# A recommendation network on one core: four tiles' last gathers go to ScalarE's queue, and the last tile's Gram matrix is built in two parts

## The diff under test

GpSimd leaves the last column to row copies in 13 tiles instead of 9. Four of them, tiles 3, 6, 10 and 13, have their 512 rows issued by ScalarE's queue: 40 in tile 0, then 12, 16 and 12 in each tile at three places between ScalarE's other work. SyncE's nine tiles are now 2, 4, 5, 7, 9, 11, 12, 14 and 15.

In the last tile the slot copies of the last group are shared between VectorE and ScalarE. The Gram products of the slots' upper half (c = 2, 3) are done with 64 stationary rows, 32 products in two parts into other banks, and their diagonal blocks are moved by VectorE and ScalarE to the banks where the turn reads them; the lower half keeps its 64 products. The picked pairs are transposed into three banks, copied and multiplied chunk by chunk, with the chunk as the outer loop. The last upper stage of batch 4 and its result are moved behind the pair products and the first hidden layer.

The hunk that declares the semaphores is left out.

```diff
--- before.py
+++ after.py
@@ -15,9 +15,12 @@
 P = 128
 
 GROUPS = [(0, 4), (4, 8), (8, 12), (12, 13)]
-SP_TILES = [2, 4, 5, 7, 8, 10, 12, 13, 15]
-ROW_TILES = SP_TILES
+SP_TILES = [2, 4, 5, 7, 9, 11, 12, 14, 15]
+ACT_TILES = [3, 6, 10, 13]
+ROW_TILES = SP_TILES + ACT_TILES
 SP_ROWS = 32
+ACT_FIRST = 40
+ACT_ROWS = (12, 16, 12,)
 BATCHES = [(0, 4), (4, 8), (8, 12), (12, 14), (14, 15), (15, 16)]
 LAST = BATCHES[-1][0]
 LAST_GROUPS = [(0, 4), (4, 8), (8, 10), (10, 12), (12, 13)]
...
@@ -214,6 +221,23 @@
 
         def last_ps(s):
             return l1_ps[0][:] if s == 1 else tr_ps[:, 0 if s == 2 else 1, :]
+
+        def two_ps(h, part):
+
+            return ((tr_ps[:, 1, :], gram_ps[:, 3, :]), (l1_ps[0][:], tr_ps[:, 0, :]))[h][part]
+
+        def two_move(h, part, q):
+
+            rows_q = slice(q * QUAD, (q + 1) * QUAD)
+            n = HALF // 2
+            src = two_ps(h, part)[rows_q, 0:n * 2 * SLOTS].rearrange("p (j c g) -> p j c g", c=2, g=SLOTS)[:, :, q - 2, :]
+            dst = gram_ps[rows_q, h, part * n * QUAD:(part + 1) * n * QUAD].rearrange(
+                "p (j g) -> p j g", g=QUAD)[:, :, 0:SLOTS]
+            return dst, src
+
+        def last_turned(c):
+
+            return (tr_ps[0:PR, 0, 0:P], tr_ps[0:PR, 1, 0:P], l1_ps[0][0:PR, 0:P])[c]
 
         def upper_cols(b):
             return (BATCHES[b][1] - BATCHES[b][0]) * P
@@ -348,8 +372,24 @@
                 nc.vector.tensor_scalar(h2[:, 1, 0:n], upper_ps(b, 1)[:, 0:n], bias_sb[:, OB2 + 1:OB2 + 2], 0.0,
                                         ALU.add, ALU.max).then_inc(upper_out, 1)
 
+            def last_group_slots(n):
+                a, b = groups(LAST)[n]
+                dve.wait_ge(transposed, LAST * NG + n + 1)
+                src = tr_ps[0:D, n % 2, 0:(b - a) * P].rearrange("p (k c h j) -> p h j c k", k=b - a, h=2, j=HALF)
+                for h in range(2):
+                    last = nc.vector.tensor_copy(slots[LAST % 2][h * D:(h + 1) * D, :, :, a:b], src[:, h])
+                last.then_inc(slots_dve, 1)
+
+            def move_twos():
+                for part in range(2):
+                    dve.wait_ge(last_two, 2 * part + 2)
+                    for h in range(2):
+                        last = nc.vector.tensor_copy(*two_move(h, part, 3))
+                last.then_inc(last_moved, 1)
+
             def turn_last_gram():
                 dve.wait_ge(gram_done, 2 * LAST + 1)
+                dve.wait_ge(last_moved, 2)
                 src = gram_ps[:, 0:2, :].rearrange("p k (j g) -> p g (k j)", g=QUAD)[:, 0:SLOTS, :]
                 nc.vector.transpose(gram_b[LAST % 2][:, 0:SLOTS, :], src).then_inc(gram_turned, 1)
 
@@ -364,7 +404,11 @@
                 src = bass.AP(tensor=flat.tensor, offset=flat.offset + QUAD + n * (QUAD + 1),
                               ap=[flat.ap[0], [QUAD + 1, SLOTS - n], [QUAD, NDELTA]])
                 nc.vector.tensor_copy(pairs_b[LAST % 2][:, n * NDELTA:NPAIR].rearrange("p (s d) -> p s d", d=NDELTA),
-                                      src).then_inc(last_picked, 1)
+                                      src).then_inc(last_high, 1)
+
+            def last_pairs_copy(c):
+                dve.wait_ge(pairs_turned, LAST + 1 + c)
+                nc.vector.tensor_copy(pairs[LAST % 2][:, c, :], last_turned(c)).then_inc(last_pairs_in[c], 1)
 
             def last_hidden2():
                 dve.wait_ge(last_l2, 2)
@@ -398,11 +442,14 @@
             hidden2(4)
             evac_features(15, 3)
             group_slots(15, 3)
-            group_slots(15, 4)
+            last_group_slots(4)
+            dve.wait_ge(slots_act, 2 * LAST + 3)
             evac_features(15, 4)
+            move_twos()
             turn_last_gram()
             pick_high_pairs()
-            pairs_copy(15)
+            last_pairs_copy(0)
+            last_pairs_copy(2)
             last_hidden2()
 
         @block.scalar
@@ -493,6 +540,20 @@
                     last = nc.scalar.copy(slots[t % 2][h * D:(h + 1) * D, :, :, NF], src[:, h])
                 last.then_inc(dense_slot, 1)
 
+            def fetch_rows(t, part):
+
+                first = ACT_FIRST + (t - 1) * sum(ACT_ROWS) + sum(ACT_ROWS[:part]) if t else 0
+                end = min(first + (ACT_ROWS[part] if t else ACT_FIRST), P * len(ACT_TILES))
+                while first < end:
+                    i, p = divmod(first, P)
+                    n = min(end - first, P - p, 32)
+                    r = row_numbers(mybir.EngineType.Activation, (len(SP_TILES) + i) * P + p, n)
+                    for k in range(n):
+                        act.dma_start(row_pair[p + k:p + k + 1, len(SP_TILES) + i, D:2 * D].bitcast(U8),
+                                      table_bytes[:, bass.ds(r[k], ROW_BYTES)]).then_inc(
+                                          row_gathered[len(SP_TILES) + i], 16)
+                    first += n
+
             def upper_act(b, s):
                 if s == 0:
                     hidden2(b)
@@ -501,6 +562,21 @@
                 elif s == 3:
                     result(b)
 
+            def last_group_slots(n):
+                a, b = groups(LAST)[n]
+                act.wait_ge(transposed, LAST * NG + n + 1)
+                src = tr_ps[D:2 * D, n % 2, 0:(b - a) * P].rearrange("p (k c h j) -> p h j c k", k=b - a, h=2, j=HALF)
+                for h in range(2):
+                    last = nc.scalar.copy(slots[LAST % 2][h * D:(h + 1) * D, :, :, NP + a:NP + b], src[:, h])
+                last.then_inc(slots_act, 1)
+
+            def move_twos():
+                for part in range(2):
+                    act.wait_ge(last_two, 2 * part + 2)
+                    for h in range(2):
+                        last = nc.scalar.copy(*two_move(h, part, 2))
+                last.then_inc(last_moved, 1)
+
             def pick_low_pairs():
                 act.wait_ge(gram_turned, LAST + 1)
                 flat = gram_b[LAST % 2][:].rearrange("p g f -> p (g f)")
@@ -508,7 +584,11 @@
                 src = bass.AP(tensor=flat.tensor, offset=flat.offset + QUAD,
                               ap=[flat.ap[0], [QUAD + 1, n], [QUAD, NDELTA]])
                 nc.scalar.copy(pairs_b[LAST % 2][:, 0:n * NDELTA].rearrange("p (s d) -> p s d", d=NDELTA),
-                               src).then_inc(last_picked, 1)
+                               src).then_inc(last_low, 1)
+
+            def last_pairs_copy(c):
+                act.wait_ge(pairs_turned, LAST + 1 + c)
+                nc.scalar.copy(pairs[LAST % 2][:, c, :], last_turned(c)).then_inc(last_pairs_in[c], 1)
 
             def last_hidden1(part):
                 m = slice(2 * part, 2 * part + 2)
@@ -541,16 +621,22 @@
                 group_slots(t, 0)
                 if t >= 1:
                     pick_pairs(t - 1)
+                    fetch_rows(t, 0)
                     hidden1(t - 1)
                 dense_slots(t)
                 if t == 0:
                     act.dma_start(w2_sb[:], ow2.rearrange("(k p) n -> p k n", p=P)).then_inc(w234_in, 16)
                     act.dma_start(w3_sb[:], ow3.rearrange("(k p) n -> p k n", p=P)).then_inc(w234_in, 16)
                     act.dma_start(w4_sb[:], ow4).then_inc(w234_in, 16)
+                if t == 0:
+                    act.wait_ge(row_step, 4)
+                fetch_rows(t, 1)
                 for stage in mid_stages(t):
                     upper_act(*stage)
                 evac_features(t, 2)
                 group_slots(t, 2)
+                if t >= 1:
+                    fetch_rows(t, 2)
             gram_copies(14, 0)
             hidden3(3)
             gram_copies(14, 1)
@@ -564,10 +650,13 @@
             evac_features(15, 2)
             group_slots(15, 2)
             hidden3(4)
-            result(4)
+            last_group_slots(4)
+            move_twos()
             pick_low_pairs()
+            last_pairs_copy(1)
             last_hidden1(0)
             last_hidden1(1)
+            result(4)
             last_hidden2()
             last_hidden3()
             last_result()
@@ -622,11 +711,7 @@
 
             def turn_pairs(t, evacuated):
                 pe.wait_ge(slots_act, evacuated)
-                if t == LAST:
-                    pe.wait_ge(feat_dve, 2 * LAST + 3)
-                    pe.wait_ge(last_picked, 2)
-                else:
-                    pe.wait_ge(pairs_picked, t + 1)
+                pe.wait_ge(pairs_picked, t + 1)
                 for c in range(PC):
                     mm = nc.tensor.transpose(tr_ps[0:PR, 0, c * P:(c + 1) * P],
                                              pairs_b[t % 2][:, c * PR:(c + 1) * PR], ident_sb[:])
@@ -710,14 +795,39 @@
                     nc.tensor.matmul(upper_ps(b, s)[0:1, 0:n], w4_sb[:], h3[:, 0:n], start=True, stop=True).then_inc(l4_done, 1)
 
             def last_gram():
+                pe.wait_ge(slots_act, 2 * LAST + 3)
                 pe.wait_ge(slots_dve, 2 * LAST + 3)
+                n = HALF // 2
+                for part in range(2):
```

(44 more changed lines are left out.)

## What the kernel has to compute

```python
h = relu(dense @ dw1 + db1)
dense_emb = relu(h @ dw2 + db2)
sparse_emb = emb_tables[f_ids, sparse_idx]                # 2048 x 26 x 64, float32
emb = concatenate([dense_emb[:, None, :], sparse_emb], axis=1)
inter = einsum('bfd,bgd->bfg', emb, emb)
iu0, iu1 = triu_indices(27, k=1)
pairs = inter[:, iu0, iu1]
z = concatenate([emb.reshape(B, -1), pairs], axis=1)      # 27 * 64 + 351
z = relu(z @ ow1 + ob1)                                   # 512
z = relu(z @ ow2 + ob2)                                   # 256
z = relu(z @ ow3 + ob3)                                   # 128
return z @ ow4 + ob4                                      # 1
```

## Where the time went without the edit

| what | value |
| --- | --- |
| time, median of 3 runs | 536.05 us |
| the profiled execution's own time | 536.3 us |
| its span in the profile | 534.5 us |
| TensorE matmul busy | 437.0 us (82%), 2,326 instructions |
| VectorE busy | 151.5 us (28%), 296 instructions |
| ScalarE busy | 147.9 us (28%), 327 instructions |
| GpSimd busy | 384.8 us (72%), 411 instructions |
| chain that ended last | GpSimd 67%, issue 24%, TensorE 5%, DMA 2%, VectorE 1% |
| granted clock of TensorE | 0.949 of full speed |
| from the last gather in the chain (issued at 511.19 us) to the end of the last activation | 21.8 us |

### One profiled run, no edit

How to read it: one execution, slowest core, us unless ns; L and a number is a source line. 1 busy time by engine, 2 the same in 40 slices (tenths; PEclk the granted TensorE clock), 3 DMA queues, 4 the chain that set the end, 5 groups by cost and what they waited for, 6 DMA issues and landing times.

```text
span 534.5 us, 8511 instructions
## 1 busy us (share of the span) xinstructions
PE 437.0 (82%) x2326; PEld 233.1 (44%) x2326; DVE 151.5 (28%) x296; ACT 147.9 (28%) x327; POOL 384.8 (72%) x411
## 2 busy tenths in 40 slices
PE   0698888586797989779696998979689699989976
PEld 0134444253353535345352544435344254546675
DVE  2002343232141333213232141433214133322422
ACT  0331423130231423124141231324023141413411
POOL 5777777777777777777777777777777777777730
PEclk9999999799797999979899898989979899999999
DMA  8553323233232323333233332323323233332310
GB/s 274 101 95 27 30 28 29 28 27 28 27 29 27 29 26 29 27 27 28 28 28 27 27 29 27 28 29 27 28 26 29 27 29 28 28 27 27 27 17 1
DMA packets 19220, 19.56 MB, mean 37 GB/s; under 512 B 9528, under 2 KB 10564, under 8 KB 19161
## 3 DMA queue, kind: packets, MB, share of 16 engines
q0 software_dynamic: 13024, 13.36, 29.9%
q1 hardware_dynamic: 4768, 4.66, 2.7%
q10 hardware_dynamic: 1382, 1.00, 0.7%
HBM read 18.99 MB, written 0.01 MB: 36 GB/s over the span
## 4 chain that ended last, share of the span: by engine, by line
POOL 67%; issue 24%; PE 5%; DMA 2%; DVE 1%; ACTq 0%; ACT 0%; POOLq 0%
POOL emb L256 65%; POOL row_pair L256 1%; PE gram_ps L581 1%; PE gram_ps L585 1%; DMA dw_sb<-dw_dram 1%; DMA emb<-table_dram,rows 1%; PE gram_ps L718 0%; DVE slots L310 0%; PE l_ps L746 0%; PE gram_ps L746 0%; POOLq L69 0%; PE tr_ps L607 0%; PE l_ps L739 0%; PE l_ps L756 0%; PE tr_ps L756 0%
## 5 line engine op out<-in xcount | busy, mean ns | idle before, releaser
L256 POOL DMA_INDIRECT emb<-table_dram,rows x398 | 376.1, 945 | 125.6 <-issue 120.8
L670 PE MATMUL l_ps<-w_sb,feat 128*128 128x512 f32 x390 | 198.8, 659 | 6.6 <-ACT feat L433 4.1
L670 PEld LDWEIGHTS l_ps<-w_sb,feat 128*128 128x128 f32 x390 | 78.3, 211 | 108.6 <-issue 85.7
L334 DVE COPY gram_c<-gram_ps 32x432 f32<-32x432 f32 x60 | 36.5, 609 | 138.6 <-PE gram_ps L649 138.2
L607 PE MATMUL tr_ps<-ident_sb,emb 128*128 128x128 f32 x195 | 34.7, 301 | 44.4 <-DMA emb<-table_dram,rows 43.3
L649 PEld LDWEIGHTS gram_ps<-slots 64*128 64x128 f32 x960 | 56.1, 188 | 27.2 <-issue 15.2
L453 ACT COPY gram_c<-gram_ps 32x432 f32<-32x432 f32 x60 | 30.6, 509 | 131.5 <-PE gram_ps L649 131.1
L649 PE MATMUL gram_ps<-slots 64*128 64x108 f32 x960 | 61.2, 277 | 7.0 <-DVE gram_c L334 7.0
L301 DVE COPY feat<-tr_ps 128x512 f32<-128x512 f32 (+2 forms) x33 | 16.1, 489 | 161.0 <-PE tr_ps L607 157.9
L607 PEld LDWEIGHTS tr_ps<-ident_sb,emb 128*128 128x128 f32 x195 | 24.0, 150 | 68.8 <-issue 67.2
L441 ACT COPY slots<-tr_ps 64x256 f32<-64x256 f32 (+1 forms) x128 | 50.5, 395 | 1.1
(11 more groups left out here) (91 smaller groups left out, 199.3 us busy)
## 6 DMA issues: line engine op xcount, KB each, us to landing
row_pair<-table_dram SPq DMA_DIRECT2D x1152, 0.2 KB
emb<-table_dram,rows POOLq DMA_INDIRECT x398, 3.3
w_sb<-ow_dram SPq DMA_DIRECT2D x3, 1024.0 KB, 9.3
w1p_sb<-ow_pairs_dram SPq DMA_DIRECT2D x1, 708.0 KB
w_sb<-ow_dram ACTq DMA_DIRECT2D x1, 512.0 KB, 4.7
w_sb<-ow_dram SPq DMA_DIRECT2D x1, 256.0 KB, 13.3
idx_raw<-idx_dram ACTq DMA_DIRECT2D x1, 208.0 KB, 3.1
row_pair<-table_dram,rows POOLq DMA_INDIRECT x9, 2.4
```

What stands on the lines that cost most here:

```text
L256: pool.indirect_dma_start(out=home[:, c % 2 * D:(c % 2 + 1) * D], out_offset=None, in_=table, in_offset=bass.IndirectOffsetOnAxis(ap=rows[ ...
L334: last = nc.vector.tensor_copy(dst, src)
L670: nc.tensor.matmul(l1_ps[t % 2][:], feat[t % 2][:, n - 1, :], w1_sb[:, n - 1, :], start=False, stop=False)
```

## Timing with the edit

The edit saved 1.4% of the run time.

The kernel after takes 529.59 us (median of 10 runs, 528.65 to 530.49), the kernel before, run beside it, 537.38 us (10 runs, 535.09 to 539.77). The ratio is 0.9857, 95% interval [0.9836, 0.9877]: 7.7 us less, 1.4%. The three runs that stood ahead of the prediction had 536.05 us, so the median of before moved up with more runs. The two profiled executions are 536.3 and 529.6 us, their spans 534.5 and 527.8 us, 6.7 us apart.

The account below looks back on a forecast made before the run. The prediction took GpSimd's issue of gathers to set the pace, with TensorE without slack after tile 12. From 536.05 us it took 4.4 us for the gathers and 2.1 us for the last tile: 529.5 us, range 526.5 to 532.5.

Parts of the forecast that it names:

- Four gathers are 5.0 us of GpSimd, but TensorE follows by about 4.4 us only: Four gathers of 1.25 us leave GpSimd, so the last data come 5.0 us earlier; TensorE shifts by about 4.4 us.
- the 0.62 us wait for a gather at tile 14's last pair: TensorE's wait for gathers from tile 12 to tile 14's last pair, 0.62 us, was claimed to close too.
- ScalarE's 512 row copies cost nothing at the end: ScalarE's copies, 0.40 us each and 16 us a tile, fit its idle gaps and end in tile 12: no cost.
- The way in which it would have ended slower: At 0.55 us per ScalarE row copy, the end comes at about 557 us; chance of slower by over 1% 0.08.
- Slot copies shared: In the last tile ScalarE takes two of eight slot copies of 0.31 us: 0.56 us off the chain.
- 96 products for 128: In the last tile 96 Gram products replace 128: about 0.6 us off, bank moves hidden behind the second half.
- the 2.15 us gap as it was: The 2.15 us gap inside the last tile's Gram products was left in the forecast unchanged.
- Pairs by chunks: In the last tile, chunked pair copies bring the first pair products forward, with the earlier transposes about 0.9 us.
- The forecast for the last tile: Shared slot copies, fewer Gram products and pair copies by chunks together take 2.1 us off the last tile.

## Review

### Why the prediction was right, and which terms were off

The prediction gave 529.5 us in a range of 526.5 to 532.5; measured were 529.59 us against 537.38 us, 7.7 us less by the ratio of 0.9857. The exact hit is luck in part: the starting figure was 1.3 us low (536.05 us in three runs, 537.38 us in ten) and the forecast saving of 6.5 us was 1.2 us low. The main cause, by experiment: the four gathers taken from GpSimd are worth 4.2 us (with the new row tiles alone 534.3 us against 538.0), and the Gram products in two parts are worth 3.6 us (with them put back as one run, the kernel after keeps only a ratio of 0.9924 of its 0.9857). Both figures carry an uncertainty of about 1.5 us. About 1.4 us of the latter is less time in the products at full clock, as two profiles show. The rest is most likely a fall of TensorE's clock, which the profiles of three other kernels with the last tile of before have; the one profile of the kernel before has none, so that some of its executions have it is inferred.

**Four gathers are 5.0 us of GpSimd, but TensorE follows by about 4.4 us only.** Right in size, and in what it rests on. GpSimd's gathers kept their 1.25 us each. In the profiles TensorE's work came 4.2 us earlier from tile 12 to tile 14 and 4.7 us earlier in the last tile; 1.0 us of it may be chance, since GpSimd happened to start at 3.98 us and not at 4.97. One part of the 4.4 us didn't come about as told: the 0.62 us wait for a gather at tile 14's last pair closed, but 0.56 us for a feature copy of ScalarE took its place, and the last 0.4 us were gained in the last tile, where a wait of 0.27 us for a gather closed. The reason was shown apart from the change: with four gathers left out of tile 5 the kernel before took 5.1 us less, with the same four left out of tile 13 0.1 us less, a ratio of 0.9998 with the interval 0.9981 to 1.0015. Up to tile 12 GpSimd sets the pace, behind it TensorE does, although the chain of waits of the kernel before runs through GpSimd almost to the end. What told it beforehand was that TensorE waited only 0.62 us for a gather at tile 14's last pair, and not GpSimd's 67% of that chain.

**ScalarE's 512 row copies cost nothing at the end.** Right. They took 0.33 to 0.37 us each in the first two tiles (0.40 expected). They weren't free on the way: TensorE waited 19.3 us for ScalarE's feature copies instead of 4.1, and 7.7 us of it in tile 0, where 40 rows stand in a row. But its waits for gathers went down from 43.3 to 23.6 us, and at tile 12 it still stood 3.69 us for a gather, so what ScalarE took there was made good by waits that got shorter. The way in which it would have ended slower, 0.55 us a row, didn't come about.

**Slot copies shared: 0.56 us off.** Right in the profiles, 0.55 us less from the transposes to the first product: VectorE's copies went from eight (2.48 us) to six (1.91 us). The runs are too coarse to show it.

**96 products for 128, 0.6 us off, the moves hidden, the 2.15 us gap as it was.** This is the term that was mis-sized, by two errors of opposite sign: measured were 1.4 us. Each product is recorded as two passes, so the 32 products with 64 stationary rows are 64 passes. They took 514.74 - 512.73 = 2.0 us, where by the old rate (256 passes in 2.55 us, 10 ns a pass) they would be 0.6 us: a pass cost 31 ns and not 10. The lower half's 128 passes took 1.28 us. The moves were hidden. But the gap of 2.15 us was no fixed fact: it was gone, and the stretch of the products came down from 4.64 to 3.22 us. With the products in one run again a gap of 2.29 us was back; with the 128 products of before in two halves, features between them, it was 0.66 us. So the gap goes with how many such short instructions follow each other.

What TensorE waits for in the gap is open; the traces point to late delivery of its instructions. The page of before has a row for an instruction queue that moved 19 blocks and 0.31 MB, 16 KB each. In the trace of before the transfer of one of these blocks starts at 519.62 us, 0.28 us before TensorE stops, and takes 1.00 us. In all six profiles with such a gap the products go on 1.4 to 1.6 us after the end of a block's transfer, be the gap 0.66 or 2.43 us long. That delivery is the cause was not tried apart. The Trainium skill ("Runtime: NRT & Kernel Launch", section "Instruction fetch mechanics") says that TensorE's instructions are streamed in 16 KiB blocks and that crossing a block's boundary is mostly hidden; the block size agrees with that row, and at 10 ns a pass the crossing was not hidden here, if it is one.

**Pairs by chunks: 0.9 us off.** Wrong in size: the net is 0.05 us in the profiles. The first pair product came 0.56 us earlier, but from it to the end the tile is 0.51 us longer. 0.31 us of that is the upper stage that was moved behind the pair products. With the chunk as outer loop both halves of the first layer are finished last, so that no activation runs beside the products (first pair product to second layer 3.19 us with that stage, before 2.78). The runs don't show this part: the kernel after without the split Gram has 0.9924 (0.9906 to 0.9941), the new row tiles alone 0.9921 (0.9893 to 0.9949). The forecast for the last tile, 0.56 + 0.6 + 0.9 = 2.1 us, agrees with the 2.02 us of the profiles (0.55 + 1.42 + 0.05) because the products gave 0.8 us more and the pairs 0.9 us less than forecast.

**What was missing: the clock.** The sum took every duration from one execution whose granted clock was 1.00 through the last tile. Six profiles have TensorE idle for over 2 us at a stretch in that tile. Five of them have the clock at 0.50 for a part of it (with the new row tiles alone from 518.2 to 526.9 us, where TensorE had been idle from 516.0 to 518.2; with four gathers left out of tile 5 for 3 us only), and only that of the kernel before has none. The two kernels with the split Gram are idle there for 0.72 us at most at a stretch, and have 1.00 to the end. The fall cost 3.5 us in the run with the new row tiles alone.

It isn't in every execution, which fits the scatter: the kernel before ran from 535.09 to 539.77 us here (2.7 and 3.2 us wide beside the experiments), the kernel after from 528.65 to 530.49. The lowest times, 535.09 and 528.65 us, are 6.4 us apart, near the forecast 6.5, and the medians 7.8. What the share of such executions is was read from scatter and single profiles only, and that the clock makes the difference between 6.5 and 7.7 us is argued, not shown; 6.7 us, the difference of the two profiles, is just inside the interval of the ratio.

That the fall belongs to idle time and not to the thin products has support in the rest of the trace. In the profile of the kernel before the clock fell ten times ahead of the last tile, each time in or up to 2 us behind idle time of TensorE of 1.7 to 4.9 us. At tile 12 it was idle from 416.1 to 419.6 us, among full-size products, and the clock was at 0.50 from 421.5 to 424.9 us. There GpSimd still set the pace, so such a fall need not lengthen the kernel. But not every such idle time has a fall behind it: in the profile of the kernel after one of 2.10 us from 135.8 us on has none. The Trainium skill ("TensorE: Matmul & The Clock Gate", "Part 1: The HAM clock gate") has a monitor that sets the clock by how busy TensorE has been; the traces agree in direction, with 1.00 before the idle time, 0.50 behind it and, with TensorE busy, 1.00 again before the end. Why it hits one idle time and not another of the same length stays unexplained.

### What to carry to other kernels

Removing work from the engine that the chain of waits names helps only up to the last place where the next engine still waits for it: find that place in the timeline, and price what is removed before it and behind it apart. In a tail of thin, very short products, look for idle time of TensorE of some 2 us before counting instructions; in five of six profiles here half the clock followed it, which cost 3.5 us in one, more than the 1.4 us that the new products saved at full clock. Take the durations of a tail from more than one execution where times scatter more than the error that the forecast may have. And don't carry a rate from one product shape to another: here a pass went from 10 to 31 ns.

### What the hardware showed that I had not expected

- TensorE's passes of 27 columns with 32 stationary rows run at 10 ns each (128 in 1.28 us), but those of 54 columns with 64 stationary rows at 31 ns (64 in 2.0 us).
- A run of such short passes stops once, for 2.11 to 2.43 us: behind 207 to 209 of 256 passes in each of the profiles with all 256 in one run. With 128 passes, other work and 128 passes the stop was 0.66 us, behind 63 passes of the second half; with 128 alone there was none.
- Idle time of TensorE of 2.04 to 2.43 us in the last tile went with half the clock in five of six profiles, whether it was that stop (2.13 us with the new row tiles alone) or a wait for VectorE (2.04 us with the products in halves).
